# Attention with scores in four PSUM banks and a gate on the attended part, three indirect DMAs under way, and a GpSimd memset between scatters of sorted rows

## The diff under test

Up to three indirect DMAs are under way instead of two. Between two scatters of sorted rows GpSimd clears a scratch of 128x256 numbers and waits for the clear before it. In attention the scores of the four classes go to four PSUM banks, with the queries of a class as they lie in 32 partitions of one transpose, in place of four zero-padded copies. The second layer's logits are made of two parts: x's own part comes with the product for q, k and v, 8 columns wider, and the attended part is transposed alone and multiplied with a gate laid out by class. The transposes of the sums and their copies are gone. Attention begins on the statistics of three chunks, and those of the other thirteen follow at step 0. DVE's work within a step is in another order, and a group's `take_logits`, `pick` and `place_rows` come at other steps.

```diff
-             ("attn", 0): 2, ("attn", 2): CHUNKS - 2,
+             ("attn", 0): 3, ("attn", 3): CHUNKS - 3,
...
+    UNDER_WAY = 3
...
+        classes = ctx.enter_context(nc.psum_tensor("classes", [P, R, 512], F32))
+        bank += [classes[:, r, :] for r in range(R)]
...
 
-            for m in (q - 1, q):
-                if m >= 0:
-                    eng.wait_ge(landed[m % 2], 16 * (m // 2 + 1))
+            for m in range(max(q - UNDER_WAY + 1, 0), q + 1):
+                eng.wait_ge(landed[m % UNDER_WAY], 16 * (m // UNDER_WAY + 1))
...
+            pauses = 0
             for q, item in enumerate(pool_order):
+                if q and item[0] == pool_order[q - 1][0] == "rows":
+                    if pauses:
+                        pool.wait_ge(paused, pauses)
+                    nc.gpsimd.memset(pause[:], 0.0).then_inc(paused, 1)
+                    pauses += 1
                 if item[0] == "rows":
                     _, k, t = item
                     if t == 0:
                         pool.wait_ge(routed, phase_no[k] + 1)
-                    if q >= 2:
-                        pool.wait_ge(landed[q % 2], 16 * (q // 2))
+                    if q >= UNDER_WAY:
+                        pool.wait_ge(landed[q % UNDER_WAY], 16 * (q // UNDER_WAY))
                     pool.indirect_dma_start(
                         out=sorted_rows, out_offset=bass.IndirectOffsetOnAxis(ap=rows[k][:, t:t + 1], axis=0),
-                        in_=x_sb[:, groups[k][0] * R + t, :], in_offset=None).then_inc(landed[q % 2], 16)
+                        in_=x_sb[:, groups[k][0] * R + t, :], in_offset=None).then_inc(landed[q % UNDER_WAY], 16)
...
+                    if ("attn", n) in norms:
+                        act.wait_ge(rstd_ready, norm_no["attn", n] + 1)
                     for r in range(R):
                         i = n * R + r
-                        last = nc.scalar.activation(qkv[:, r, :], bank[1][:, r * QKV:(r + 1) * QKV], ACT.Copy,
-                                                    scale=rstd_a[:, i:i + 1])
-                    last.then_inc(qkv_scaled, 1)
+                        nc.scalar.activation(qkv[:, r, :], bank[1][:, r * QKVG:r * QKVG + QKV], ACT.Copy,
+                                             scale=rstd_a[:, i:i + 1])
+                    nc.scalar.activation(raw_x1[:, n * R:(n + 1) * R, :],
+                                         bank[1][:, 0:R * QKVG].rearrange("p (r n) -> p r n", r=R)[:, :, QKV:QKVG],
+                                         ACT.Copy).then_inc(qkv_scaled, 1)
                 if j + 3 < CHUNKS:
                     copy_chunk("attn", j + 3)
                 if 0 <= j < CHUNKS:
...
-                    for r in range(R):
-                        s = slice(r * CLASS_CH, (r + 1) * CLASS_CH)
-                        last = nc.scalar.activation(q_by_class[s, r, :], bank[2][s, 0:P], ACT.Copy)
-                    last.then_inc(q_ready, 1)
+                    nc.scalar.activation(q_T[:], bank[1][:, 0:P], ACT.Copy).then_inc(q_ready, 1)
                     for h in range(CLASS_HEADS):
-                        last = nc.scalar.activation(k_by_head[:, h, :], bank[2][:, P:2 * P], ACT.Copy,
+                        last = nc.scalar.activation(k_by_head[:, h, :], bank[1][:, P:2 * P], ACT.Copy,
...
+                if 0 <= j - 1 < CHUNKS:
+                    act.wait_ge(att_T_done, j)
+                    nc.scalar.activation(att_T[:], bank[0][:, 0:P], ACT.Copy).then_inc(att_T_copied, 1)
...
+            def gate_for_attention():
+                dve.wait_ge(blocks_cleared, 2)
+                dve.wait_ge(gate_rows_loaded, 16 * R * CLASS_HEADS)
+                own()
+                for r in range(R):
+                    s = slice(r * CLASS_CH, (r + 1) * CLASS_CH)
+                    nc.vector.tensor_tensor(gate_by_class[s, r, :], gate_rows[s, :], gate_mean[s, :],
+                                            ALU.subtract).then_inc(gate_ready, 1)
...
-                n = groups[k][1] * R
+                at, n = groups[k][0] * R, groups[k][1] * R
                 dve.wait_ge(logits_done, sum(groups[k]) + k[0] * CHUNKS)
-                done(nc.vector.tensor_copy(raw[:, 0:n], logits_of(k)))
+                own()
+                done(nc.vector.tensor_tensor(raw[:, 0:n], logits_of(k), raw_x1[:, at:at + n, :], ALU.add))
...
+                    n = j - 1
+                    dve.wait_ge(ctx_done, n + 1)
+                    if n >= 2:
+                        dve.wait_ge(att_T_done, n - 1)
+                    mine = attended[:, n % 2]
+                    got = bank[6][:, 0:R * ROWS * PAIR].rearrange("p (w d) -> p w d", d=HEAD_DIM + 1)
+                    done(nc.vector.reciprocal(inv_sum[:], got[:, :, HEAD_DIM]))
+                    own()
+                    nc.vector.tensor_tensor(mine, got[:, :, 0:HEAD_DIM],
+                                            inv_sum[:].unsqueeze(2).to_broadcast([P, R * CLASS_HEADS, HEAD_DIM]),
+                                            ALU.mult).then_inc(ctx_used, 1)
+                    dve.wait_ge(ctx_used, n + 1)
+
+                    chunk = x_sb[:, n * R:(n + 1) * R, :]
+                    theirs = bass.AP(chunk.tensor, chunk.offset,
+                                     [chunk.ap[0], [W + HEAD_DIM, R], [R * HEAD_DIM, CLASS_HEADS], [1, HEAD_DIM]])
+                    nc.vector.tensor_tensor(theirs, theirs, mine.rearrange("p (r h) d -> p r h d", r=R),
+                                            ALU.add).then_inc(x2_ready, 1)
+                    dve.wait_ge(x2_ready, n + 1)
+                    moments("ffn1", n)
+
+                if 0 <= j + 1 < CHUNKS:
+                    dve.wait_ge(scores_done, j + 2)
+
+                placing = None
+                for g in range(LAST):
+                    seen = sum(groups[1, g])
+                    if j == seen + 1:
+                        take_logits((1, g))
+                    if j == seen + 3:
+                        placing = place_rows((1, g))
+                        next(placing)
+
+                def shift(s):
+                    n = j + 1
+                    sc = classes[:, 2 * s:2 * s + 2, 0:CLASS_HEADS * SEQ].rearrange("p r (h q) -> p r h q", q=SEQ)
+                    m = row_max[:, 8 * s:8 * s + 8].rearrange("p (r h) -> p r h", r=2)
+                    done(nc.vector.tensor_reduce(m, sc, AX.X, ALU.max))
+                    own()
+                    nc.vector.tensor_tensor(
+                        probs[:, n % 2, 2 * s:2 * s + 2, :].rearrange("p r (h q) -> p r h q", q=SEQ), sc,
+                        m.unsqueeze(3).to_broadcast([P, 2, CLASS_HEADS, SEQ]), ALU.subtract).then_inc(shifted, 1)
+
+                if 0 <= j + 1 < CHUNKS:
+                    shift(0)
                 if 0 <= j + 2 < CHUNKS:
                     n = j + 2
                     dve.wait_ge(qkv_scaled, n + 1)
@@ -786,6 +879,10 @@
                                             qkv[:, :, 0:2 * CLASS_CH].rearrange("p r (s n) -> p r s n", s=2),
                                             bqkv_sb[:, :, 0:2 * CLASS_CH].rearrange("p r (s n) -> p r s n", s=2),
                                             ALU.add).then_inc(qk_ready, 1)
+                if 0 <= j + 1 < CHUNKS:
+                    shift(1)
+                if 0 <= j + 2 < CHUNKS:
+                    n = j + 2
                     for b in range(2):
                         s = slice(b * SEQ, (b + 1) * SEQ)
                         for h in range(2):
@@ -799,37 +896,8 @@
                                 v_pairs[h * SEQ:(h + 1) * SEQ, n % V_SLOTS, :, :, b, col:col + HEAD_DIM],
                                 pair(qkv), pair(bqkv_sb), ALU.add)
                     last.then_inc(v_ready, 1)
-
-                if 0 <= j - 1 < CHUNKS:
-                    n = j - 1
-                    dve.wait_ge(ctx_done, n + 1)
-                    got = bank[6][:, 0:R * ROWS * PAIR].rearrange("p (w d) -> p w d", d=HEAD_DIM + 1)
-                    done(nc.vector.reciprocal(inv_sum[:], got[:, :, HEAD_DIM]))
-                    own()
-                    nc.vector.tensor_tensor(attended[:], got[:, :, 0:HEAD_DIM],
-                                            inv_sum[:].unsqueeze(2).to_broadcast([P, R * CLASS_HEADS, HEAD_DIM]),
-                                            ALU.mult).then_inc(ctx_used, 1)
-                    dve.wait_ge(ctx_used, n + 1)
-
-                    chunk = x_sb[:, n * R:(n + 1) * R, :]
-                    mine = bass.AP(chunk.tensor, chunk.offset,
-                                   [chunk.ap[0], [W + HEAD_DIM, R], [R * HEAD_DIM, CLASS_HEADS], [1, HEAD_DIM]])
-                    nc.vector.tensor_tensor(mine, mine, attended[:].rearrange("p (r h) d -> p r h d", r=R),
-                                            ALU.add).then_inc(x2_ready, 1)
-                    dve.wait_ge(x2_ready, n + 1)
-                    moments("ffn1", n)
-
-                if 0 <= j + 1 < CHUNKS:
-                    n = j + 1
```

(153 more changed lines are left out.)

36 lines of the change are left out of this document (17 added, 19 removed).

## What the kernel has to compute

```python
x = x + 0.5 * ffn(layernorm(x))      # top-1 of 8 experts, each 128 -> 512 -> 128 with relu
x = x + attention(layernorm(x))      # 16 heads of 8 channels
x = x + 0.5 * ffn(layernorm(x))      # the same expert weights

# attention: head h sees the tokens with t % 4 == h % 4 of a segment of 256, 64 of them
scores = einsum("bshqd,bshkd", q, k) / sqrt(8);  probs = softmax(scores);  ctx = probs @ v
# ffn: logits = x @ gate_w.T + gate_b; the expert is the argmax
```

## Baseline

| what | value |
|---|---|
| median of 3 runs (lowest to highest) | 646.32 us (644.82 to 646.44) |
| profiled execution, its span | 641.3 us, 639.4 us |
| PE busy | 473.4 us, 74% |
| DVE busy | 319.3 us, 50% |
| ACT busy | 287.2 us, 45% |
| POOL busy | 266.9 us, 42% |
| 240 to 260 us: PE busy, POOL busy, share of DMA | 0.00 us, 12.03 us, 0.12 |
| 300 to 340 us: PE, DVE, ACT busy | 34.10, 26.52, 30.54 us |
| 600 to 640 us: PE busy, POOL busy, share of DMA | 3.92 us, 22.58 us, 0.09 |

### Its profile

One profiled execution on the slowest core, in us unless ns is written; L12 is line 12 of the kernel. 1 busy time (PEld: TensorE's weight loads), 2 busy tenths in 40 slices (PEclk: granted clock), 3 DMA queues, 4 the chain that ended last, 5 costly groups with the idle time before them and its releaser, 6 DMA issues.

```text
span 639.4 us, 13528 instructions
## 1 busy us (share of the span) xinstructions
PE 473.4 (74%) x4058; PEld 442.4 (69%) x4058; DVE 319.3 (50%) x1220; ACT 287.2 (45%) x892; POOL 266.9 (42%) x288
## 2 busy tenths in 40 slices
PE   2995397997999910028787888986899996999700
PEld 2995397997999900015666767765799996999700
DVE  2457663663666500014666756495486752555300
ACT  1320063565465600016778757655265563566400
POOL 1156666435444556300000036035555455444664
PEclk9999998999899965556999878777599997999955
DMA  8913474875786301380000001031476675776110
GB/s 236 356 58 132 143 248 144 279 234 176 250 288 239 118 31 38 80 209 2 1 1 3 2 23 50 2 110 48 127 247 243 216 281 181 246 243 246 55 32 26
DMA packets 72933, 90.22 MB, mean 141 GB/s; under 512 B 11261, under 2 KB 49410, under 8 KB 72736
## 3 DMA queue, kind: packets, MB, share of 16 engines
q1 hardware_dynamic: 63504, 71.23, 34.0%
q0 software_dynamic: 8640, 17.52, 8.4%
q10 hardware_dynamic: 720, 0.60, 0.3%
HBM read 23.81 MB, written 19.62 MB: 68 GB/s over the span
## 4 chain that ended last, share of the span: by engine, by line
PE 43%; DMA 21%; ACT 11%; issue 10%; DVE 6%; POOL 5%; SPq 3%; POOLq 0%; ACTq 0%; DVEq 0%
PE bank L977 15%; PE bank L966 14%; DMA sorted_rows<-x_sb,rows 14%; PE bank L932 3%; DMA x<-y_rows,tile_rows 3%; PE bank L1027 3%; POOL out_x L428 3%; PE bank L956 2%; PE bank L922 2%; ACT k_by_head L495 2%; SPq L388 2%; ACT probs L502 2%; ACT q_by_class L492 2%; PE bank L1042 2%; ACT probsT L484 2%
## 5 line engine op out<-in xcount | busy, mean ns | idle before, releaser
L457 ACT ACTIVATE hT<-bank,stage_w 128x128 f32<-128x128 f32 x568 | 161.6, 368 | 147.6 <-PE bank L966 144.5
L420 POOL DMA_INDIRECT sorted_rows<-x_sb,rows x128 | 123.2, 962 | 242.2 <-DVE rows L655 167.7
L966 PE MATMUL bank<-xT,stage_w 128*128 128x128 f32 x1136 | 155.4, 282 | 0.5 <-DVE xT L734 0.3
L977 PE MATMUL bank<-w_sb,hT 128*128 x1136 | 153.8, 280 | 0.2 <-DVE y_rows L750 0.2
L966 PEld LDWEIGHTS bank<-xT,stage_w 128*128 128x128 f32 x1136 | 143.6, 198 | 1.1 <-issue 1.1
L977 PEld LDWEIGHTS bank<-w_sb,hT 128*128 128x128 f32 x1136 | 141.7, 196 | 0.9 <-issue 0.9
L428 POOL DMA_INDIRECT x<-y_rows,tile_rows x71 | 70.4, 991 | 63.5 <-DMA x<-y_rows,tile_rows 25.8
L428 POOL DMA_INDIRECT out_x<-y_rows,tile_rows x71 | 70.3, 990 | 62.0 <-DMA out_x<-y_rows,tile_rows 21.5
L734 DVE COPY xT<-bank 128x128 f32<-128x128 f32 x142 | 41.0, 290 | 77.0 <-PE bank L956 75.2
L922 PE MATMUL bank<-cst,x_sb 128*128 128x128 f32 x192 | 41.1, 354 | 44.7 <-DMA x_sb<-x 44.7
L449 ACT ACTIVATE xc_T<-bank 128x512 f32<-128x512 f32 x48 | 28.7, 600 | 99.4 <-PE bank L922 99.4
(11 more groups left out here) (94 smaller groups left out, 429.3 us busy)
## 6 DMA issues: line engine op xcount, KB each, us to landing
stage_w<-w_pack SPq DMA_DIRECT2D x142, 322.0 KB
tile_rows<-sorted_rows SPq DMA_DIRECT2D x142, 68.0 KB, 2.0
x_sb<-x SPq DMA_DIRECT2D x16, 268.0 KB, 5.5
x_sb<-in_x SPq DMA_DIRECT2D x16, 256.0 KB, 5.3
w_pack<-in_w SPq DMA_DIRECT2D x1, 2048.0 KB, 9.6
w_sb<-in_w SPq DMA_DIRECT2D x1, 2048.0 KB, 11.6
sorted_rows<-x_sb,rows POOLq DMA_INDIRECT x128
sorted_rows<-filler SPq DMA_DIRECT2D x17, 68.0 KB, 8.6
```

What stands on the lines that cost most here:

```text
L420: pool.indirect_dma_start(out=sorted_rows, out_offset=bass.IndirectOffsetOnAxis(ap=rows[k][:, t:t + 1], axis=0), in_=x_sb[:, groups[k][0] ...
L457: last = nc.scalar.activation(hT[:, n % HIDDEN, c, :], bank[n % HIDDEN][:, c * P:(c + 1) * P], ACT.Relu, bias=stage_w[:, n % WEIGHT_SLOTS, ...
L966: last = nc.tensor.matmul(bank[n % HIDDEN][:, c * P:(c + 1) * P], stage_w[:, w, c * P:(c + 1) * P], xT[:, n % DEEP, :], start=True, stop=True)
L977: last = nc.tensor.matmul(bank[4 + n % 2][:, 0:D], hT[:, n % HIDDEN, c, :], w2_sb[:, bass.ds(expert[i], 1), c, :], start=(c == 0), stop=(c ...
```

## Timing with the edit

New time over old: 0.828, so faster.

The changed kernel takes 530.01 us (median of 10 runs, 527.68 to 534.63), the kernel before 645.1 us (10 runs, 634.99 to 648.82): 115 us less. The ratio on record, 0.828 with a 95% interval of 0.823 to 0.833, is of fast runs alone and leaves out the slower ones of the ten before; the two medians by themselves stand at 0.822. The profiled execution took 532.55 us, its span is 530.7 us.

The account below looks back on a forecast made before the run. It took GpSimd's scatters, ending after TensorE's matmuls, to bound both expert layers, and ScalarE and DVE to stay in attention's chain. 646 - 28 - 25 - 8 - 25 + 4 = 564 us; predicted 565 us, range 545 to 596 us.

Parts of the forecast that it names:

- 25 us for the second: Second expert layer's tail: the 57 outputs after its last sorted rows at 531 us end near 610 us, 25 us off.
- the first of these terms: First expert layer's tail: from 131.8 us, 71 scatters at 1.3 to 1.5 us end at 224 to 238 us, 28 us off.
- the strongest way to a slower end: Three transfers share one queue, each lands later; both tails stay, memset delays 128 row scatters by 0.4 us: 655 us; slower 0.03.
- The memset: Between row scatters on GpSimd: adds 0.3 to 0.4 us to each, delaying the first groups' rows by 4 us.
- Attention's early start: Start of attention on three chunks instead of sixteen: 8 us taken of TensorE's 12.3 us wait after its first products.
- The steps of attention: Inside attention, 8.3 us a chunk: cheaper scores, smaller gate product, one q copy give 1.5 us a chunk, 25 us in sixteen.

## Looking back

### Why the prediction was wrong

The forecast was 565 us, in a range of 545 to 596 us; the kernel takes 530 us. The direction was right, and so was the mechanism of the larger half, the scatters. The sum of the gains was too small: 82 us forecast, 108.7 us in the spans, 115 us between the medians. The larger part of what was missing lies in attention.

- **Main cause of the outcome: with two indirect DMAs under way GpSimd's output scatters fell behind TensorE and ended 40 and 31 us after its last products; with three they end 9 and 3 us after them.** The prediction gave 28 us for the first layer and 25 us for the second. With three under way and the memset alone, on the old attention, the kernel took 576.4 us, 67.5 us less than before and more than half of the whole. Its trace puts 31 us before attention and 28 us behind the last product. So the mechanism was right, and both terms were read a little short.
- **That the first of these terms came so close was partly luck.** It rested on 71 scatters from 131.8 us on, at 1.3 to 1.5 us each. They took 1.55 us each on average (1.89 us before), which is more, and began at 126.1 us, which is earlier, and the two misses cancel. In the second layer the last 57 scatters took 1.49 us each (1.83 us before), which gives 19 us, where 1.39 us each was forecast; the other 9 to 10 us come from rows and first outputs that were done sooner.
- **Three transfers only sharing one queue, the strongest way to a slower end, did not happen.** A landing still takes 2.3 us in the chain (226.99 to 229.29 us, for one), and GpSimd goes on issuing at 0.98 us and a gap of 0.30 us.
- **The memset was put down as 4 us lost against the kernel before; the third transfer gives that back.** The changed kernel without the memset took 520.9 us, so its gross cost is 9 us. But before, the rows also waited for landings while other traffic ran: the 64 scatters of the first layer's rows took from 29.0 to 131.4 us before and take from 29.0 to 125.8 us after. The start of TensorE's last run of products in that layer moved by 1.3 us only.
- **Attention's early start was put at 8 us of a wait of 12.3 us; it is worth the wait.** With attention waiting for all sixteen chunks again the kernel took 542.1 us, 12 us more, and none of it was given back in the steps. The stage itself went from 15.4 to 3.9 us, 11.5 us.
- **The steps of attention came close for another reason than the one given.** The prediction counted 1.5 us in each of sixteen chunks, from cheaper scores, a smaller gate and fewer copies (that is 24 us; it writes 25). Measured are 27.1 us in 15 steps, 1.8 us each. With the old scores put back, four copies of q and products over all 128 rows, the steps took 142.6 us, more than the 138.8 us before: the whole gain hangs on the scores, and the gate's smaller product gave nothing while the old scores stood. With the four copies alone put back the kernel took 545.7 us, 16 us more, and with the contraction as well 558.7 us, another 13 us. So about half lies in the copies and what they hold up, and half in products that went from 1.95 to 0.69 us a chunk at the full clock. The copies do not hide: ScalarE set a step of the kernel before, and when they are put back they stand in the chain of waits with 13 us.
- **The step that failed: attention was priced by its chunks alone, and its end was left out.** From the last scaling of qkv to the second layer's first transpose it went from 33.8 to 21.9 us, 11.9 us that had no term. The whole of attention, start included, shrank by 50.5 us where 33 us was forecast; of the 17.5 us between, 11.9 us is this end, 3.5 us the start and 2.1 us the steps. In the chain of the kernel before, the last chunks' sums are transposed, copied and multiplied with the gate one after another at the lower clock (0.50 from 449.5 to 457 us), with nothing beside them:

```profile
449.89 0.97 PE bank L922 x4
...
450.88 0.61 ACT xc_T L449
...
451.63 1.85 PE bank L932 x8
453.47 0.96 PE bank L922 x4
...
454.46 0.61 ACT xc_T L449
...
455.11 1.89 PE bank L932 x8
457.02 0.30 DVE raw L595
```

In the chain of the kernel after, the attended values of the last chunks need one transpose and one short product each, between work that both kernels do:

```profile
366.77 0.21 PE bank L1137
366.98 1.83 PE bank L1154 x32
368.81 0.57 PE classes L1008 x2
...
372.22 0.21 PE bank L1137
...
374.61 0.30 DVE attended L838
...
376.88 0.29 DVE raw L642
```

From the last attended values to the logits that DVE takes (`raw`) it was 9.6 us before (447.38 to 457.02 us) and is 2.3 us after (374.61 to 376.88 us): 7.4 us of the 11.9 us lie on the gate's own path. With the old scores in the changed kernel the end stayed at 23.0 us, so the scores are not its cause. That it comes from the gate's other form is read from these two chains; the gate was not tried alone.

- **The range did not allow for several terms that were all short.** 17.5 us of the 26.7 us by which the spans differ from the sum lie in attention (50.5 against 33 us), 3.6 us in the second layer, and 5.6 us before attention, where 28 us of gain and 4 us of loss were forecast and 29.6 us of gain were measured. The other 6 us are the distance of the profiled executions from their medians (641.3 against 645.1 us, 532.6 against 530.0 us).

### What to carry to other kernels

Where an engine issues transfers whose landing takes longer than issuing a few of them, the number under way sets their pace. Take the time from an issue to its landing, add the time from the landing to the next start that waited for it, and divide by the number under way; once that is below the issue with its gap, more under way gives nothing as long as landings stay this short. Here, in the kernel before, it is 2.32 and 0.83 us (234.81 to 237.13 to 237.96 us), 1.6 us each with two. By an estimate from the same figures it is 1.05 us with three, below the 1.29 us of issue and gap, and 1.29 us is what the scatters then took. The landing alone, halved, would have said that two are enough. While other traffic runs, landings take longer, and scatters still waited for them with three under way, 17 us in the first layer; four under way was not tried. Count a software pipeline as start, steps and end, each with its own rows, since what hides in a full step stands alone in the last ones. Do not write off a short copy on the ring that sets the step: three of 0.27 us, with what they held up, were worth about as much here as products made 1.3 us shorter.

### What the runs showed of the hardware

Products that contract over 32 rows, each class in rows of its own, ran beside each other: sixteen pieces took 0.69 us at the full granted clock, against 1.95 us when each took all 128 rows, to the same four banks and of the same columns, a factor of 2.8. The 144 records of the changed kernel from 280 to 340 us have a mean length of 457 ns and keep TensorE busy for 7.1 us in all, so by the records about nine run at a time, where 32 records of 386 ns in 3.9 us made about three at a time before (318 to 335 us). The Trainium skill, in "TensorE: Matmul & The Clock Gate", section "Why this matters for your kernels", says that such products in distinct groups of rows run at the same time and gives 3.07 for four of them with 512 columns; the 2.8 here, with 256 columns of f32, agrees in size.

A scatter of 128 rows of 536 bytes took about 2.3 us from issue to landing, with two under way and with three, while memory was quiet. The Trainium skill, in "DMA: Bandwidth & Descriptors", section "Anatomy of one DMA", puts about 2.0 us of such a transfer down to a fixed part, mostly the receipt of the write; the trace agrees in size, and no run here splits it.

The sixteen pieces of the scores took 3.15 us at the lower clock and 1.95 us at the full one in the kernel with the scores as before. The granted clock averaged 0.65 from 240 to 280 us in the changed kernel, after 13.8 us in which TensorE did nothing, and 0.95 from 280 to 320 us.
